# Four graph layers on one core: 26 of 782 columns of the sort's scatter by SyncE and ScalarE one record at a time, and layer 0's mean summed by TensorE

## The diff under test

Two blocks of 13 columns (the last 13 of turn 2, and the first 13 of the last turn) are taken from GpSimd's scatter. TensorE transposes their places so that one partition holds the 128 places of a column, ScalarE copies them to SBUF as whole numbers, and then SyncE (first block) and ScalarE (second block) load 16 places at a time into registers and issue one DMA of 16 bytes a record: 1664 each. GpSimd waits for both at its end. For layer 0's mean, the counts are copied out of PSUM earlier, after the first table, and TensorE makes the sums over windows and partitions in one chain of 50 products (the counts of a window, broadcast, times the product table's window), ahead of its part in the list of pairs. To free semaphores, the output stage shares two that exist instead of four of its own, with the same order of work; that part of the diff is left out here.

```diff
--- before.py
+++ after.py
@@ -38,6 +38,7 @@
 QT, QP = HT // 4, HP // 4
 RING, MRING = 7, 4
 SLOTS = RING * BG
+ONE_LOAD = 16
 GROUPS_T = [(0, 4), (4, 8), (8, 11), (11, 14)]
 assert HT % SLOTS == 0 and HT % (MRING * BG) == 0 and HT % 4 == 0 and HP % 4 == 0 and QP <= P
 assert HP - HT == 2 * BG and NW - 1 <= 2 * BG
@@ -47,6 +48,8 @@
 CS = 34
 TURNS = LS // CS
 FIRST = 3 * CS
+OWN = 13
+OWN_AT = (FIRST - OWN, (TURNS - 1) * CS)
 NOWHERE = 1 << 20
 assert 0 < REM < P and CS * TURNS == LS and TURNS % 2 == 1
 PD, LD = 100, E // 100
@@ -92,6 +95,10 @@
     "prefix_ready": "their sums over earlier partitions, and all",
     "feed_ready": "a turn of the scatter by source is laid out",
     "ranked": "the ranks of the columns after the first turns",
+    "places_turned": "places of the records that SyncE and scalar scatter, transposed, in PSUM",
+    "places_back": "and in SBUF, as whole numbers",
+    "row_scattered0": "records scattered one by one by SyncE",
+    "row_scattered1": "by scalar",
     "scatter_go": "(a place for a wait before scatters)",
     "scattered0": "records of even turns scattered by source",
     "scattered1": "those of odd turns",
...
@@ -531,6 +534,19 @@
         column_out(t, PS_)
     column_out(LS - 1, REM)
     done.n, rows.n = n_done + 2 * LS, n_rows + 16 * LS
+
+
+def scatter_rows(eng, S, K, table, places, k):
+
+
+    for c in range(OWN):
+        for e0 in range(0, P, ONE_LOAD):
+            at = some_offsets(eng, places[c:c + 1, k, :], e0, ONE_LOAD, E - 1)
+            for u in range(ONE_LOAD):
+                e = e0 + u
+                eng.dma_start(table[ds(at[u], 1), :], K["rec0_sb"][e:e + 1, OWN_AT[k] + c, :])\
+                    .then_inc(S[f"row_scattered{k}"].sem, 16)
+    eng.wait_ge(S[f"row_scattered{k}"].sem, 16 * P * OWN)
 
 
 def by_partition(ap):
@@ -838,6 +854,7 @@
     COLS = 10
     with Memory(nc) as m:
         idx_ring = m.sb("scatter_rows", [P, 2, CS], I32)
+        places_own = m.sb("own_places", [OWN, 2, P], I32)
         rec_ring = m.sb("scatter_recs", [P, 2, COLS * (REC0 + EAD)])
         srcI, dstI, typI = (m.sb(n, [PD, LD], I32) for n in ("by_dst_src", "by_dst_dst", "by_dst_type"))
         posI = srcI
@@ -858,8 +875,7 @@
         run_no, run_i = m.sb("run_no", [P, 2 * BG]), m.sb("run_i", [P, 2 * BG], I32)
         wide_rest, wide_parts = m.sb("w1c_rest", [KA, G0, F]), m.sb("w1c_parts", [KA, 3, G0, F], BF16)
         term, is_term, takes = m.sb("term", [KA, 1]), m.sb("is_term", [KA, NT]), m.sb("takes_part", [KA, 3])
-        big = K["QN"][:, 0:NW, :]
-        red = m.sb("mean_sum", [P, 2, F])
+        red = m.sb("mean_sum", [P, F])
         ea_b = m.sb("attr_sum", [2, P])
         flag, flagI = m.sb("flag", [PD, 2]), m.sb("flag_i", [1, 1], I32)
         dwin, dwinI = m.sb("dst_window", [PS_, LS]), work_all[:, 1, 0:LS].bitcast(I32)
@@ -891,6 +907,8 @@
             for h in range(2):
                 sp.dma_start(d["attr1"][h * HROWS:h * HROWS + HALF, :], d["edge_attr_16"][h * HALF:(h + 1) * HALF, :])\
                     .then_inc(S["rec_out"].sem, 16)
+            sp.wait_ge(S["places_back"].sem, 1)
+            scatter_rows(sp, S, K, d["rec0"], places_own, 0)
             sp.wait_ge(S["rec_made"].sem, 4)
             for h in range(2):
                 sp.dma_start(d["ids1"][h * HROWS:h * HROWS + HALF, :].rearrange("(p t) c -> p t c", p=PH),
@@ -920,7 +938,7 @@
         @block.gpsimd
         def _(pool):
 
-            def turn(t, h, reuse=None, last=False):
+            def turn(t, h, reuse=None, last=False, columns=range(CS)):
                 if reuse is not None:
                     pool.wait_ge(S[f"scattered{h}"].sem, reuse)
                 nc.gpsimd.tensor_copy(idx_ring[0:PS_, h, :], K["pos0"][:, ds(t * CS, CS)])\
@@ -929,7 +947,7 @@
                                       K["rec0_sb"][:, ds(t * CS, CS), :]).then_inc(S["feed_ready"].sem, 1)
                 pool.wait_ge(S["feed_ready"].sem, 2 * t + 2)
                 pool.sem_inc(S["scatter_go"].sem, 1)
-                for k in range(CS):
+                for k in columns:
                     parts = REM if last and k == CS - 1 else PS_
                     nc.gpsimd.indirect_dma_start(
                         d["rec0"][:, :], bass.IndirectOffsetOnAxis(ap=idx_ring[0:parts, h, k:k + 1], axis=0),
@@ -939,15 +957,17 @@
             nc.gpsimd.iota(place[:, :], [[1, LD]], base=0, channel_multiplier=LD,
                            allow_small_or_imprecise_dtypes=True).then_inc(S["iota_made"].sem, 1)
             turn(1, 1)
-            turn(2, 0, 16 * CS)
+            turn(2, 0, 16 * CS, columns=range(CS - OWN))
             pool.wait_ge(S["ranked"].sem, 1)
             with pool.Fori(1, TURNS // 2 - 1) as i:
                 turn(2 * i + 1, 1, 16 * CS * i)
-                turn(2 * i + 2, 0, 16 * CS * (i + 1))
+                turn(2 * i + 2, 0, 16 * CS * (i + 1) - 16 * OWN)
             turn(TURNS - 2, 1, 16 * CS * (TURNS // 2 - 1))
-            turn(TURNS - 1, 0, 16 * CS * (TURNS // 2), last=True)
-            pool.wait_ge(S["scattered0"].sem, 16 * CS * (TURNS // 2 + 1))
+            turn(TURNS - 1, 0, 16 * CS * (TURNS // 2) - 16 * OWN, last=True, columns=range(OWN, CS))
+            pool.wait_ge(S["scattered0"].sem, 16 * CS * (TURNS // 2 + 1) - 32 * OWN)
             pool.wait_ge(S["scattered1"].sem, 16 * CS * (TURNS // 2))
+            for k in range(2):
+                pool.wait_ge(S[f"row_scattered{k}"].sem, 16 * P * OWN)
 
             pool.wait_ge(S["flag_made"].sem, 1)
             pool.wait_ge(S["rec_out"].sem, 64)
@@ -991,9 +1011,17 @@
         @block.scalar
         def _(act):
 
+            def places_back(k):
+                act.wait_ge(S["places_turned"].sem, k + 1)
+                nc.scalar.activation(places_own[:, k, :], cps[0:OWN, k, 0:P], ACT.Copy)\
+                    .then_inc(S["places_back"].sem, 1)
+            places_back(0)
             act.wait_ge(S["ids_in"].sem, S["ids_in"].n + 48)
             for c, part in enumerate((srcI, dstI, typI)):
                 nc.scalar.activation(ids[:, :, c], part[:, :], ACT.Copy).then_inc(S["rec_made"].sem, 1)
+            places_back(1)
+            act.wait_ge(S["places_back"].sem, 2)
+            scatter_rows(act, S, K, d["rec0"], places_own, 1)
 
         @block.vector
         def _(v):
@@ -1099,6 +1127,14 @@
 
             step(nc.vector.memset(tab[:, :, :, :], 0.0))
             tile_table(nc, step, K, tmp, K["tot0"][:, :], T0, 0, E, tab[:, 0, :, :])
+            v.wait_ge(S["counted"].sem, LD // COLS + TURNS)
+            inv = K["inv_count"]
+            step(nc.vector.tensor_copy(inv[:, :], cps[:, 0, 0:NKEY]))
+            step(nc.vector.tensor_reduce(K["deg"][:, :], inv[:, :].rearrange("p (w r) -> p w r", r=R), AX.X, ALU.add))
+            step(nc.vector.tensor_copy(K["deg_f"][:, :], cps[:, 0, NKEY:NKEY + NW]))
+            step(nc.vector.tensor_copy(K["out_deg"][:, :], cps[:, 1, 0:NW]))
+            v.wait_ge(S["attr_summed"].sem, 1)
+            nc.vector.tensor_copy(ea_b[:, :], fps[0:2, P:2 * P]).then_inc(S["mean_parts"].sem, 1)
             window, tile, spare = (tmp[3][:, k, :] for k in range(3))
             for h in range(2):
                 found = runs_of_half(nc, step, K, tmp[0], tmp[1], tot[:, h, :])
@@ -1148,25 +1184,13 @@
                 step(nc.vector.scalar_tensor_tensor(wide, parts[i], takes[:, i:i + 1], wide, ALU.mult, ALU.add))
 
 
-            v.wait_ge(S["counted"].sem, LD // COLS + TURNS)
-            inv = K["inv_count"]
             pair_list(nc, v, S, step, K, cps[:, 1, :], runs, runsI, places, sums, marks, pair_f, pair_rows)
-            step(nc.vector.tensor_copy(inv[:, :], cps[:, 0, 0:NKEY]))
-            step(nc.vector.tensor_reduce(K["deg"][:, :], inv[:, :].rearrange("p (w r) -> p w r", r=R), AX.X, ALU.add))
             step(nc.vector.tensor_scalar(inv[:, :], inv[:, :], 1.0, None, ALU.max))
             step(nc.vector.reciprocal(inv[:, :], inv[:, :]))
-            step(nc.vector.tensor_copy(K["deg_f"][:, :], cps[:, 0, NKEY:NKEY + NW]))
-            step(nc.vector.tensor_copy(K["out_deg"][:, :], cps[:, 1, 0:NW]))
-
-            for i, (t, n) in enumerate((("QN", "deg"), ("PN", "out_deg"))):
-                step(nc.vector.tensor_tensor(big, K[t][:, 0:NW, :], over_f(K[n][:, :], NW), ALU.mult))
-                step(nc.vector.tensor_reduce(red[:, i, :], big.rearrange("p w f -> p f w"), AX.X, ALU.add))
-            v.wait_ge(S["attr_summed"].sem, 1)
-            step(nc.vector.tensor_copy(ea_b[:, :], fps[0:2, P:2 * P]))
-            nc.vector.tensor_tensor(red[:, 0, :], red[:, 0, :], red[:, 1, :], ALU.add).then_inc(S["mean_parts"].sem, 1)
+
             v.wait_ge(S["mean_ready"].sem, 1)
 
-            mean = red[:, 1, :]
+            mean = red[:, :]
             step(nc.vector.scalar_tensor_tensor(mean, mps, 1.0 / E, K["b1"][:, :], ALU.mult, ALU.add))
             step(nc.vector.tensor_tensor(mean, K["b1"][:, :], mean, ALU.subtract))
```

(34 more changed lines are left out.)

## The program it belongs to

```python
edge_index = jnp.stack([src, dst])                    # 100000 edges, 3125 nodes, 128 features
x = _layernorm(x + _L0_gnn_ref(x, edge_index, edge_attr_2, ...), axis=-1)
x = _layernorm(x + _L1_gnn_ref(x, edge_index, ...), axis=-1)
x = _layernorm(x + _L2_gnn_ref(x, edge_index, edge_type_8, ...), axis=-1)
x = _layernorm(x + _L3_gnn_ref(x, edge_index, edge_attr_16, ...), axis=-1)

def _L0_gnn_ref(x, edge_index, edge_attr, W1, b1, gamma, beta, W2, b2):
    row, col = (edge_index[0], edge_index[1])
    ef = jnp.concatenate([x[row], x[col], edge_attr], axis=-1)
    h = ef @ W1 + b1
    mu = jnp.mean(h, axis=0)                          # over all edges
    var = jnp.mean((h - mu) ** 2, axis=0)
    h = (h - mu) * jax.lax.rsqrt(var + BN_EPS) * gamma + beta
    h = jax.nn.relu(h)
    msgs = h @ W2 + b2
    sums = jax.ops.segment_sum(msgs, row, num_segments=n_nodes)
    ...
```

## Baseline

| what | value |
|---|---|
| device time, median of 3 | 7340.76 us (7340.02 to 7348.5) |
| the profiled execution's own time / its span | 7337.76 / 7336.1 us |
| mean granted TensorE clock | 0.686 |
| busy over the span: PE, DVE, ACT, POOL | 4026.5, 3627.3, 1016.1, 4612.3 us |
| GpSimd's scatter of the sort, L934, x782 | 773.2 us busy, mean 989 ns, 250.3 us idle before them |
| ScalarE's only wait over 100 us up to 1300 us (L1502, the first work of the edge MLP) | 1047.4 us |

### One profiled run, no edit

The page is one execution under the profiler, slowest core; times in us unless marked ns, Lnnn a source line. Parts: engine busy times, 40 slices in busy tenths (PEclk is TensorE's granted clock), DMA queues, the critical chain, the costliest instruction groups (busy, mean ns, idle before and its releaser), DMA issues. The chain is left out here.

```text
span 7336.1 us, 94949 instructions
## 1 busy us (share of the span) xinstructions
PE 4026.5 (55%) x24517; PEld 3505.3 (48%) x24525; DVE 3627.3 (49%) x8648; ACT 1016.1 (14%) x2015; POOL 4612.3 (63%) x4812
## 2 busy tenths in 40 slices
PE   1035764656658888877777833333633333555555
PEld 0023543555547777667666532323423333554554
DVE  8999886666668777434444322222322222332323
ACT  1000001222225433311111100000100000111111
POOL 3777776777760100177777477777477776777674
PEclk6555555666669999866666766666766666777778
DMA  2000002333346200222222322222322221322221
GB/s 72 10 2 2 2 4 73 105 108 107 105 113 233 75 0 0 81 52 52 52 52 52 103 52 52 52 52 52 106 52 52 52 52 44 72 58 56 55 57 45
DMA packets 422341, 443.28 MB, mean 60 GB/s; under 512 B 314460, under 2 KB 329910, under 8 KB 422002
## 3 DMA queue, kind: packets, MB, share of 16 engines
q0 software_dynamic: 152688, 264.85, 14.4%
q1 hardware_dynamic: 260614, 124.34, 6.3%
q10 hardware_dynamic: 8928, 52.83, 1.8%
HBM read 339.63 MB, written 108.40 MB: 61 GB/s over the span
## 5 line engine op out<-in xcount | busy, mean ns | idle before, releaser
L2178 POOL DMA_INDIRECT Y_rows<-scratch_Y,rel_rows x2352 | 2256.4, 959 | 902.7 <-issue 716.2
L2332 PE MATMUL acc<-Y_rows,onehot 128*128 x5040 | 977.5, 381 | 1412.6 <-SPq L2123 1301.0
L2332 PEld LDWEIGHTS acc<-Y_rows,onehot 128*128 128x128 f32 x5040 | 943.5, 292 | 1440.4 <-issue 1440.3
L2227 DVE TENSOR_SCALAR onehot<-col,loc,edge_weight 128x128 f32<-128x128 f32 x2520 | 667.9, 368 | 1485.4 <-PE acc L2332 1485.4
L2472 POOL DMA_INDIRECT T_rows<-scratch_T,dir_rows x784 | 755.6, 964 | 305.7 <-issue 246.9
L1395 POOL DMA_INDIRECT Q_rows<-scratch_Q,rows x806 | 764.5, 949 | 267.5 <-issue 222.6
L934 POOL DMA_INDIRECT scratch_rec<-scatter_recs,scatter_rows x782 | 773.2, 989 | 250.3 <-issue 231.4
L1547 PE MATMUL psum_h<-PN,onehotT 128*128 x1612 | 521.4, 464 | 409.3 <-ACT attr_termsT L1502 214.3
L1547 PEld LDWEIGHTS psum_h<-PN,onehotT 128*128 128x128 f32 x1612 | 423.1, 321 | 473.3 <-issue 436.3
L2581 PE MATMUL acc<-w1e_wide,attrT 112*128 112x128 f32 x1568 | 301.4, 349 | 361.8 <-DVE messages L2497 332.0
L2581 PEld LDWEIGHTS acc<-w1e_wide,attrT 112*128 112x128 f32 x1568 | 266.0, 254 | 387.8 <-DVE messages L2497 343.7
(11 more groups left out here) (484 smaller groups left out, 6615.2 us busy)
## 6 DMA issues: line engine op xcount, KB each, us to landing
scratch_c<-c_gamma ACTq DMA_DIRECT2D x62, 832.0 KB
c_in<-scratch_c SPq DMA_DIRECT2D x62, 832.0 KB, 4.4
scratch_Y<-Y_window SPq DMA_DIRECT2D x75, 512.0 KB, 2.6
Y_rows<-scratch_Y,rel_rows POOLq DMA_INDIRECT x2352, 2.5
slots<-scratch_rec SPq DMA_DIRECT2D x806, 2.0 KB
Q_rows<-scratch_Q,rows POOLq DMA_INDIRECT x806
T_rows<-scratch_T,dir_rows POOLq DMA_INDIRECT x784
scratch_rec<-scatter_recs,scatter_rows POOLq DMA_INDIRECT x782
```

The lines of the kernel that those rows point to most:

```text
L2178: nc.gpsimd.indirect_dma_start(rows[:, to, :], None, table, bass.IndirectOffsetOnAxis(ap=K["rel_rows"][:, t:t + 1], axis=0))\
L2227: made = nc.vector.tensor_scalar(oh[:, h, u, :], K["col"][:, 0:P], loc[:, t], K["weight"][:, t], ALU.is_equal, ALU.mult)
L2332: added = nc.tensor.matmul(ps[:, ds(win[u], P)], oh[:, h, u, :], rows_f[:, ds(at[u], F)], start=False, stop=True, skip_group_check=True)
```

## Forecast, written ahead of the run

The prediction took VectorE to set the end of the sort, with GpSimd shortened too and the single records hidden: 7340.8 less 20 gives 7321 us, with a range from 7314 to 7370.

## On the chip

Run time stayed within half a per cent, down by 0.34%.

The changed kernel takes 7319.82 us (median of 6 runs, 7308.28 to 7325.87), against 7342.57 us for the kernel before (median of 6, 7335.92 to 7351.02): ratio 0.9966, 95% interval 0.9954 to 0.9979. It is faster by 22.75 us. The profiled execution took 7308.28 us (span 7306.8 us), 29.5 us less than that of before; of this the trace places 22.2 us at the end of the sort, and the rest in the stages behind it. The gathers of the relational layers alone, one line from its first to its last start, span 3104.4 us after and 3108.2 us before. Such drift belongs to the execution: over the seven traces of this case the time from the sort's barrier to the end runs from 6190 to 6202 us, and the two kernels that keep the output stage's own semaphores lie inside that (6197.5 and 6198.1 us), so no effect of the shared ones shows.

A forecast was written before the change was run, and what follows sets the result against it.

The forecast's parts named there:

- who sets the end: End of the sort: VectorE's last work at 1132.0 us, GpSimd's last scatter at 1128.1 us; VectorE sets the end.
- VectorE's term: End of the sort: the mean's four wide passes and the wait behind them go; VectorE ends 20.3 us earlier, near 1112 us.
- GpSimd's term: GpSimd's scatter in the sort: 26 fewer calls take 33 to 34 us off; it ends near 1095 us.
- the estimate: ScalarE's single records: 0.44 us each, 8.2 us a block of 16, an end near 1060 us, hidden.
- The way to the other side: Records cost 0.51 us or queues slow each other: ScalarE ends near 1175 us, kernel about 7383 us; slower by over 0.2%: 0.27.
- ScalarE's deadline: ScalarE's single records start at 202 us and have 910 us to VectorE's new end: 8.75 us for each block of 16.

## Review

### Why the prediction was right in the total and wrong on who came last

The prediction was 7321 us and the kernel took 7319.8 us. That is a gain of 22.75 us, of which the trace shows 22.2 us at the end of the sort stage. That the total fits is in part luck: two steps missed and nearly cancelled.

**The main cause.** Two engines stood close together at the end of the sort, and the change shortened both. In the kernel before GpSimd came last, 10.3 us behind the end of its last scatter (the scatters' landing, a flag's load, a branch, and a DRAIN of 5.7 us before the barrier, to 1138.4 us); VectorE was done at 1132.2 us. With both shortened the stage's barrier moved from 1138.6 to 1116.4 us. Neither half does this alone: with only the 26 columns given to SyncE and ScalarE the barrier moved by 6 us (the kernel took 7328.4 us against 7333.7 us, ratio 0.9992, interval 0.9982 to 1.0001), and with only the mean moved to TensorE by 2.4 us (7333.9 us against 7333.7 us, ratio 1.0001, interval 0.9991 to 1.0011). Neither time alone is clear of no change, so the split rests on the barrier in the traces. The two sum to 8 us, and together they give 22 us. After the change VectorE is last, as forecast: it ends at 1116.2 us and GpSimd's drain at 1095.2 us.

**The step that failed: who sets the end.** The prediction took the end of an engine's last busy instruction for its end, and put VectorE last in the kernel before (1132.0 us against 1128.1 us for GpSimd). The trace had the answer in VectorE's wait of 7.0 us at the barrier and in the two drains: GpSimd's took 5.7 us, VectorE's 17 ns. The conclusion drawn from it, that shortening one engine alone would give little, held; but by it the scatter alone would have been worth nothing and the mean alone about 4 us, and they moved the stage's end by 6 and 2.4 us.

**VectorE's term was too large.** The prediction counted 20.3 us for the four wide passes and the wait behind them, and put the cost of moving the copies of the counts at nothing. VectorE ended 16.0 us earlier. The copies now stand right behind the one-hot turns, and there they wait 4.39 us for TensorE, which is still summing the last turn. With the counts copied some 11 us later that wait was gone and VectorE was done 3 us earlier still.

**How the errors cancelled.** 20.3 us less 4.3 us on VectorE's chain gives 16.0 us, and the 6.2 us that VectorE no longer waits for GpSimd at the barrier give the 22.2 us. Nothing ties the 4.3 us to the 6.2 us, so their cancelling is luck.

**GpSimd's term was too small.** 26 columns at 1.26 to 1.31 us gave 33 to 34 us; the end of the last scatter moved by 42.1 us. The columns that leave take the slowest time with them. In the kernel before, two scatters beside the wide passes for the mean took 3.21 and 3.70 us. Beside the 25 short passes in which VectorE makes the marks for the list of pairs, a scatter takes 1.23 us and not 0.96 us. The passes, and the scatters where they end:

```profile
1062.32 38.56 DVE L775 TENSOR_TENSOR onehot_local<-places,col 25x1408 bf16<-25x1408 f32 x25
...
1100.49 1.23 POOL L934 DMA_INDIRECT scratch_rec<-scatter_recs,scatter_rows  x1 [0.30 <-issue]
1102.03 0.96 POOL L934 DMA_INDIRECT scratch_rec<-scatter_recs,scatter_rows  x1 [0.30 <-issue]
```

A pass comes every 1.54 us there and so does a scatter, with its 0.30 us of idle time: each scatter takes one pass's turn. The Trainium skill, page "SBUF — State Buffer", section "SBUF: two separate sides", calls the pair of ports that VectorE and GpSimd share an exclusive lock, which a VectorE operation with two inputs in SBUF also takes against a GpSimd operation that reads SBUF; the trace agrees in that both long scatters start within 3.49 us passes with two such inputs and end 0.8 us behind them, and with the mean alone moved to TensorE only one was left, of 3.88 us, beside the one remaining pass. The error cost nothing here, since GpSimd is now 21 us ahead of VectorE.

**The single records were hidden, as forecast, and cheaper than the estimate.** The prediction took 8.2 us for a block of 16 records, with 0.44 us a record, and feared 9.4 us, from dearer records or from two queues that slow each other. A block took 7.78 us on ScalarE, and no less when SyncE wasn't issuing. Its register loads take 1.31 us (median), so a record costs 0.40 us, of which the issue itself is 222 ns, against 333 ns for the loads of 128 rows behind the 0.51 us that the estimate started from. ScalarE ended at 1013 us and not 1060 us.

**The way to the other side.** The prediction's rival was that ScalarE's records end last; at 13 columns they didn't. With 16 columns each instead of 13, ScalarE's records ran to 1199.2 us and the kernel took 7405.6 us, 72 us over the kernel before on the same chip (one run). ScalarE's deadline is earlier than VectorE's end, though, and not that end, as the prediction had it: GpSimd waits for the records and has its tail behind that wait, so the stage ended at 1208.2 us, 9 us behind the last record.

What stays open is what GpSimd's drain does. It took 5.7 us where a scatter had ended 4.6 us before it, and 4.4 us where the last scatter lay 128 us back, so most of it isn't the landing of GpSimd's scatters. What it does instead no run shows.

### What to carry to other kernels

Before a stage's end is put down to an engine, look at the barrier: compare when each engine's drain ends, not when its last busy instruction does, because GpSimd's last scatter was followed by 10 us that count as no work. Where two engines end within a few microseconds of each other, price the change as the later of the two new ends and shorten both; each half alone gained 6 and 2.4 us of the 22. When work moves to an idle engine one small item at a time, give it only as much as it can finish ahead of the wait for it (here 13 columns for each engine were hidden, with ScalarE's records issued 103 us ahead of the stage's end, 4 each gave all but 5 of the 22 us, and 16 each lost three times the gain), and when reads of a result move earlier, look whether it is there by then.

### What the runs showed of the hardware

- GpSimd's drain at a stage's barrier took 4.4 to 5.7 us, VectorE's 17 ns and ScalarE's 14 ns. GpSimd's whole tail behind its last scatter was 9.1 to 10.3 us, where it had no single records to wait for.
- A DMA of one row of 16 bytes at a register's address took SyncE 218 ns and ScalarE 222 ns to issue, against 333 ns for one of 128 rows; with its register operations it costs 0.40 us. SyncE and ScalarE both issued them side by side from 205 to 914 us; a block of 16 cost 7.74 us on ScalarE and 7.86 us on SyncE there, against 8.2 and 8.1 us where only one issued. With 2048 records a queue ScalarE's block cost 7.77 us on average.
- The single records cost GpSimd nothing: its scatter's median is 958 ns in the kernel before and in the changed one.
- A GpSimd indirect scatter beside a VectorE pass with two inputs in SBUF ended 0.8 us behind the pass: 3.21, 3.70 and 3.88 us in place of 0.96 us. Beside a row of short such passes, one every 1.54 us, it took 1.23 us, one scatter a pass.
